# A gated recurrence over gathered rows: padded table rows, statistics in seven sets, and a later place for the last raw rows

### Which function is being tuned?

```python
h = jnp.maximum(_layernorm(x, axis=-1), 0.0)        # x: 6250 x 128
seq = h[col].reshape(n, 32, 128)                    # 32 gathered rows per node
def step(carry, x_t):
    h, c = carry
    gates = x_t @ w_ih.T + h @ w_hh.T + b           # 512 wide
    i, f, g, o = jnp.split(gates, 4, axis=-1)
    c = sigmoid(f) * c + sigmoid(i) * tanh(g)
    h = sigmoid(o) * tanh(c)
    return (h, c), None
return x + h_last @ w_lin.T + b_lin
```

### What was edited?

The table in HBM has 49 * 128 rows, so the last store writes 128 rows and not 106; the load of the last tile of `x` is split into 96 and 10 rows. Statistics come in seven sets with places of their own: one set joins the last tiles of `x` with the first raw ones, and the last raw set is asked for in the third of the first units. The correction of the root takes one operation less. Four buffers hold normed tiles, not two. The tail's indices are scaled at slot 24 of the loop, not ahead of the second set. The raw tiles 36 to 47 are taken four at a time after the first three units, not in one block ahead of them.

```diff
-ROOT_OPS = 6
+TAIL_IDX_SLOT = 24
+LAST_ASKED = 2
+ROOT_OPS = 5
+ROOT_SLOTS = 4
+NORMED = 4
...
-    table = nc.dram_tensor("gate_table", (n_nodes, gates), F32, kind="Internal").ap()
+    table = nc.dram_tensor("gate_table", (n_tiles * P, gates), F32, kind="Internal").ap()
...
-        STAT_CHUNKS = [("x", 0, 4, None), ("x", 4, 12, None), ("x", 12, 24, 0), ("x", 24, 36, 6),
-                       ("first", 0, 12, 12), ("x", 36, 48, 18), ("first", 12, 24, 26), ("first", 24, 36, 41),
-                       ("first", 36, 48, None)]
+        SETS = [[("x", 0, FIRST_TILES)], [("x", FIRST_TILES, 12)], [("x", 12, 24)], [("x", 24, 36)],
+                [("x", 36, 48), ("first", 0, 12)], [("first", 12, 24)], [("first", 24, 36), ("first", 36, 48)]]
+        STARTS = {("x", 12, 24): (0, 3), ("x", 24, 36): (4, 2), ("x", 36, 48): (10, 2), ("first", 0, 12): (16, 2),
+                  ("first", 12, 24): (31, 2), ("first", 24, 36): (45, 2)}
+        SLOT_COUNT = 53
+        ASKED = {c: STARTS[chunks[-1]][0] + (chunks[-1][2] - chunks[-1][1]) // STARTS[chunks[-1]][1] - 1
+                 for c, chunks in enumerate(SETS) if chunks[-1] in STARTS}
...
-        normed = sb("normed", [P, 2, dim])
+        normed = sb("normed", [P, NORMED, dim])
...
-            store_tile(full_tiles, 0, tail)
+            store_tile(full_tiles, 0, P)
...
-            roots_at = {0: 1} | {start + 8: c for c, (*_, start) in enumerate(STAT_CHUNKS) if start is not None}
+            roots_at = {0: 1} | {asked + ROOT_SLOTS // 2: c for c, asked in ASKED.items()}
...
                     if is_split(i, k):
                         round_h(i, k)
+                    if raw_unit(i, k) and k == LAST_ASKED:
+                        take_roots(len(SETS) - 1)
...
-            for t in range(2):
+            for t in range(FIRST_TILES):
                 norm_tile(t)
-            dve.wait_ge(tail_idx_loaded, 16)
-            nc.vector.tensor_scalar(tail_idx[:, :], tail_idx[:, :], ROW, None, ALU.mult).then_inc(tail_idx_scaled, 1)
-            chunk_here(1)
...
+            for slot in range(SLOT_COUNT):
+                t = slot + FIRST_TILES
+                if t < n_tiles:
+                    norm_tile(t)
+                begun = [(chunk, start, n) for chunk, (start, n) in STARTS.items()
+                         if start <= slot < start + (chunk[2] - chunk[1]) // n]
+                for (src, t0, t1), start, n in begun:
+                    if slot == start:
+                        chunk_here(src, t0, t1)
+                    here = range(t0 + n * (slot - start), t0 + n * (slot - start + 1))
+                    for u in here:
+                        row_stats(src, u)
+                    for u in here:
+                        row_moments(src, u)
+                for c, asked in ASKED.items():
+                    if slot == asked:
+                        ask_roots(c)
+                    if slot == asked + ROOT_SLOTS:
+                        take_scales(c)
+                        known_first += sum(u1 - u0 for s, u0, u1 in SETS[c] if s == "first")
+                if not begun:
+                    for f in range(normed_first, min(known_first, normed_first + 2)):
+                        norm_first(f)
+                        normed_first += 1
+                if slot == TAIL_IDX_SLOT:
+                    dve.wait_ge(tail_idx_loaded, 16)
+                    nc.vector.tensor_scalar(tail_idx[:, :], tail_idx[:, :], ROW, None, ALU.mult
+                                            ).then_inc(tail_idx_scaled, 1)
...
-            last_chunk = len(STAT_CHUNKS) - 1
-            chunk_here(last_chunk)
-            for t in range(*STAT_CHUNKS[last_chunk][1:3]):
-                row_stats("first", t)
-            for t in range(*STAT_CHUNKS[last_chunk][1:3]):
-                row_moments("first", t)
-            for op in range(ROOT_OPS + 1):
-                root_op(op, last_chunk)
+            def last_first_rows(r):
+                src, t0, t1 = STAT_CHUNKS[-1]
+                here = range(t0 + TPG * r, min(t0 + TPG * (r + 1), t1))
+                if here:
+                    chunk_here(src, here.start, here.stop)
+                    for u in here:
+                        row_stats(src, u)
+                    for u in here:
+                        row_moments(src, u)
+                    if here.stop == t1:
+                        ask_roots(len(SETS) - 1)
+                if r == LAST_ASKED + 1:
+                    take_scales(len(SETS) - 1)
...
-                        for f in range(normed_first, min(full_tiles, TPG * (raw + 5))):
+                        last_first_rows(raw)
+                        known = known_first if raw <= LAST_ASKED else full_tiles
+                        for f in range(normed_first, min(known, TPG * (raw + 4))):
```

More of the change, by code:

```diff
@@ L103, in sem @@
             return ctx.enter_context(nc.semaphore(name))
-        STAT_CHUNKS = [("x", 0, 4, None), ("x", 4, 12, None), ("x", 12, 24, 0), ("x", 24, 36, 6),
-                       ("first", 0, 12, 12), ("x", 36, 48, 18), ("first", 12, 24, 26), ("first", 24, 36, 41),
-                       ("first", 36, 48, None)]
-        x_col, first_col, chunk_cols = {full_tiles: 0}, {}, []
-        n_cols = 1
[L112 to L118, removed]
+        FIRST_CHUNK = 12
+        SETS = [[("x", 0, FIRST_TILES)], [("x", FIRST_TILES, 12)], [("x", 12, 24)], [("x", 24, 36)],
+                [("x", 36, 48), ("first", 0, 12)], [("first", 12, 24)], [("first", 24, 36), ("first", 36, 48)]]
+        STAT_CHUNKS = [chunk for chunks in SETS for chunk in chunks]
+        STARTS = {("x", 12, 24): (0, 3), ("x", 24, 36): (4, 2), ("x", 36, 48): (10, 2), ("first", 0, 12): (16, 2),
[3 more added lines that the diff above has]
+                 for c, chunks in enumerate(SETS) if chunks[-1] in STARTS}
+        x_col, first_col, set_cols, set_of = {full_tiles: 0}, {}, [], {("x", full_tiles): 0}
+        n_cols = 1
+        for c, chunks in enumerate(SETS):
+            col0 = n_cols if c else 0
+            for src, t0, t1 in chunks:
+                for t in range(t0, t1):
+                    (x_col if src == "x" else first_col)[t] = n_cols + t - t0
+                    set_of[src, t] = c
+                n_cols += t1 - t0
+            set_cols.append(slice(col0, n_cols))
         x_sb = sb("x_sb", [P, n_tiles, dim])
@@ L164, in slot_of @@
             return (sched.full(0, k) - BIG) % SLOTS
-        x_chunks = [(t0, t1) for src, t0, t1, _ in STAT_CHUNKS if src == "x"]
+        x_chunks = [(t0, t1) for src, t0, t1 in STAT_CHUNKS if src == "x"]
         x_loaded = [sem(f"x_loaded{k}") for k in range(len(x_chunks) + 1)]
@@ L189, in lstm_gnn @@
         residual_ready = sem("residual_ready")
-        first_landed = [sem(f"first_landed{k}") for k in range(full_tiles // FIRST_CHUNK)]
+        first_landed = [sem(f"first_landed{r}") for r in range(BIG)]
         first_normed = sem("first_normed")
@@ L263, in _ @@
                                  ).then_inc(idx_loaded[0], 16)
-                    sp.dma_start(x_sb[0:tail, full_tiles, :], x[full_tiles * P:n_nodes, :]
+                    n0, even = full_tiles * P, tail - tail % 16
+                    sp.dma_start(x_sb[0:even, full_tiles, :], x[n0:n0 + even, :]).then_inc(x_loaded[len(x_chunks)], 16)
+                    sp.dma_start(x_sb[even:tail, full_tiles, :], x[n0 + even:n_nodes, :]
                                  ).then_inc(x_loaded[len(x_chunks)], 16)
@@ L351, in _ @@
                     bass.IndirectOffsetOnAxis(ap=step_idx[:, 0, f:f + 1].bitcast(U32), axis=0),
-                ).then_inc(first_landed[f // FIRST_CHUNK], 16)
+                ).then_inc(first_landed[f // TPG], 16)
             for k in range(4):
@@ L401, in transpose_tile @@
                 wait_from_one(pe, feat_ready, t - 1)
-                nc.tensor.transpose(ps[:, 2 + b, 0:n], normed[0:n, b, :], ident[0:n, 0:n]
+                nc.tensor.transpose(ps[:, 2 + b % 2, 0:n], normed[0:n, b, :], ident[0:n, 0:n]
                                     ).then_inc(tile_transposed, 1)
@@ L413, in four_tiles @@
                 for k in range(4):
-                    transpose_tile(4 * c + k + 1, (k + 1) % 2, tail if last and k == 3 else P)
+                    transpose_tile(4 * c + k + 1, (k + 1) % NORMED, tail if last and k == 3 else P)
                     table_tile(4 * c + k, k, P)
@@ L579, in _ @@
             act.dma_start(b_lin_row[:, :], b_lin.rearrange("(a n) -> a n", a=1)).then_inc(biases_loaded, 16)
[L581 to L584, removed]
             def relu_tile(t, n):
@@ L596, in copy_tile, with take_roots @@
                                      ).then_inc(table_row_ready, 1)
+            def take_roots(c):
+                cols = set_cols[c]
+                act.wait_ge(root_step, ROOT_OPS * c + 1)
+                nc.scalar.activation(root[:, cols], var_eps[:, cols], ACT.Sqrt).then_inc(sqrt_done, 1)
             take_roots(0)
             relu_tile(0, P)
```

(73 more changed lines are left out.)

### What did one profiled run look like?

How to read it: one execution, slowest core, us unless ns; L and a number is a source line. 1 busy time by engine, 2 the same in 40 slices (tenths; PEclk the granted TensorE clock), 3 DMA queues, 4 the chain that set the end, 5 groups by cost and what they waited for, 6 DMA issues and landing times.

```text
span 1983.6 us, 41254 instructions
## 1 busy us (share of the span) xinstructions
PE 1888.6 (95%) x11166; PEld 1539.5 (78%) x11166; DVE 1366.7 (69%) x2409; ACT 1419.6 (72%) x2549; POOL 1455.4 (73%) x1543
## 2 busy tenths in 40 slices
PE   5899999999999999999999999999999999999998
PEld 2358788888888888787777887777877778877787
DVE  5787667776676676666666666666666666666665
ACT  3686777777777777777777777777777777777775
POOL 6466777777777777777777777777777777777774
PEclk9999999999999999999999999999999999999999
DMA  7666677777767676677766777777777776776776
GB/s 225 211 196 195 211 216 214 214 214 214 214 215 214 215 213 215 214 213 215 215 213 215 214 215 214 214 215 213 216 213 215 214 214 213 214 214 214 215 224 178
DMA packets 152348, 422.09 MB, mean 213 GB/s; under 512 B 33646, under 2 KB 46370, under 8 KB 152228
## 3 DMA queue, kind: packets, MB, share of 16 engines
q0 software_dynamic: 120656, 393.58, 65.0%
q1 hardware_dynamic: 31422, 27.13, 4.4%
q10 hardware_dynamic: 150, 0.27, 0.1%
HBM read 404.84 MB, written 16.02 MB: 212 GB/s over the span
## 4 chain that ended last, share of the span: by engine, by line
POOL 45%; issue 21%; DVE 15%; ACT 9%; PE 8%; POOLq 1%; SPq 1%; DMA 0%; DVEq 0%; ACTq 0%
POOL rows L384 45%; DVE cell L862 4%; ACT cell L621 4%; DVE input_part L847 4%; DVE h_lo L881 4%; ACT ps L615 4%; PE ps L408 2%; PE ps L514 2%; PE ps L526 1%; PE ps L527 1%; PE ps L528 1%; ACT tanh_c L650 1%; DVE ps L855 1%; DVE ps L876 1%; PE ps L468 0%
## 5 line engine op out<-in xcount | busy, mean ns | idle before, releaser
L384 POOL DMA_INDIRECT rows<-gate_table,step_idx x1488 | 1408.1, 946 | 463.2 <-issue 446.5
L514 PE MATMUL ps<-ident,rows 128*128 128x128 f32 x5952 | 790.9, 274 | 48.7 <-DMA rows<-gate_table,step_idx 33.2
L514 PEld LDWEIGHTS ps<-ident,rows 128*128 128x128 f32 x5952 | 682.6, 141 | 198.8 <-issue 87.9
L615 ACT ACTIVATE ps<-ps,bias_cols 128x512 f32<-128x512 f32 (+1 forms) x1235 | 759.7, 637 | 56.6 <-PE ps L528 46.1
L526 PE MATMUL ps<-h_hi,w_hh_hi 128*128 128x512 f32 x1488 | 653.7, 439 | 0.0
L527 PE MATMUL ps<-h_lo,w_hh_hi 128*128 128x512 f32 x1488 | 589.0, 396 | 0.0
L528 PE MATMUL ps<-h_hi,w_hh_lo 128*128 128x512 f32 x1488 | 586.3, 394 | 0.0
L650 ACT ACTIVATE tanh_c<-cell 128x512 f32<-128x512 f32 (+1 forms) x416 | 252.0, 606 | 433.1 <-DVE cell L862 432.6
L876 DVE TENSOR_TENSOR ps<-ps,tanh_c 128x512 f32<-128x512 f32 x372 | 260.3, 700 | 275.4 <-ACT tanh_c L650 275.4
L855 DVE TENSOR_TENSOR ps<-ps,cell 128x512 f32<-128x512 f32 (+1 forms) x403 | 268.6, 666 | 192.5 <-ACT ps L615 192.5
L528 PEld LDWEIGHTS ps<-h_hi,w_hh_lo 128*128 128x128 f32 x1488 | 280.0, 188 | 69.0
(11 more groups left out here) (57 smaller groups left out, 385.0 us busy)
## 6 DMA issues: line engine op xcount, KB each, us to landing
tail_rows<-gate_table SPq DMA_DIRECT2D x3286, 2.0 KB
rows<-gate_table,step_idx POOLq DMA_INDIRECT x1488, 3.7
gate_table<-rows SPq DMA_DIRECT2D x48, 256.0 KB, 2.4
out<-x_sb SPq DMA_DIRECT2D x12, 256.0 KB
x_sb<-x SPq DMA_DIRECT2D x3, 768.0 KB, 9.4
step_idx<-steps SPq DMA_DIRECT2D x32, 24.5 KB
rows<-x,step_idx POOLq DMA_INDIRECT x48, 3.0
x_sb<-x SPq DMA_DIRECT2D x1, 512.0 KB, 5.6
```

The costliest lines, as they stand in the source:

```text
L384: pool.indirect_dma_start(rows[:, slot, j, :], None, table, bass.IndirectOffsetOnAxis(ap=step_idx[:, s, g * TPG + j:g * TPG + j + 1].bitca ...
L514: last = nc.tensor.matmul(ps[:, base + q, j * P:j * P + m], src[:, q * hid:(q + 1) * hid], ident[0:m, 0:m], start=(j == 0), stop=first_ste ...
L615: return nc.scalar.activation(bank, bank, ACT.Sigmoid, bias=bias_cols[:, q:q + 1])
```

### What were the times without the change?

| | before |
|---|---|
| median of three runs | 1986.03 us (1984.12 to 1989.78) |
| profiled execution, its own time | 1985.45 us |
| span of the profiled execution | 1983.6 us |
| PE / PEld busy | 1888.6 / 1539.5 us |
| DVE / ACT / POOL busy | 1366.7 / 1419.6 / 1455.4 us |
| gathers from the table (POOL, 1488) | 1408.1 us busy, 463.2 us idle before them, 446.5 of it issue |

### Did it help?

Run time stayed within half a per cent, down by 0.25%.

| | before | after |
|---|---|---|
| median | 1985.87 us (15 runs, beside those of after) | 1980.93 us (1978.49 to 1982.17, 15 runs) |
| ratio, 95% interval | | 0.9975 [0.9968, 0.9982] |
| profiled execution, its own time / span | 1985.45 / 1983.6 us | 1980.9 / 1979.1 us |
| first gather from the table | 89.31 us | 67.56 us |
| first cell of the first-step units (DVE) | 92.43 us | 69.81 us |

The forecast was 1968 us, between 1961 and 1976, so a gain of 18 us. The change is faster by 4.9 us, about a quarter of that, and inside the 0.3% to which the forecast gave a chance of 0.03. The rows of the table say where the rest went: at the first cell the changed kernel is 22.6 us ahead, at the first recurrent unit only 4.1 us.

The account below looks back on a forecast made before the run. The bound was taken to be a run-in: table building, then twelve first-step units, before units fed by GpSimd's gathers; the end moves with the recurrent units' start. Gains 7 + 10 + 6 less 5 make 18 us: 1968 us, between 1961 and 1976.

Parts of the forecast that it names:

- the statistics spread over them: First-step units: spreading the statistics was to cost a further 1 us, counted against the gain.
- the late root: Last square root inside the first-step units: two table loads of about 1.3 us and a wait across engines, costing 4 us.
- the index wait: Table phase: VectorE stood 8.18 us for the tail's indices before the second set of statistics; about 7 us were to go.
- the table's rate: Table phase: four normed buffers and roots four slots ahead were to bring 10 of 14 us, through more matmuls per 10 us.
- the waits around the roots: First units: waits of 3.22 us on VectorE and 5.94 us on ScalarE, about 6 us of them on the path.
- raw gathers and stores pressed into one stretch: Table phase, strongest way to the other side: stores delayed, table length kept, late root and slower TensorE clock; 1992 us, slower 0.01.
- The early gathers: After the padded last store: raw gathers, ending near 67 us, hold the queue, so the store's sooner landing becomes stall.
- a slower clock: TensorE after the late root, in the 1992 us case: a slower clock, given no size of its own.

### Why was the prediction wrong?

**The main cause.** The change was forecast to bring 18 us by a faster table phase, and brought 4.9 us, because its last line shortens by one unit the lead in the first-step units, that is how many units ahead VectorE norms the raw rows that TensorE will transpose. Put back in the changed kernel, that lead gives 1968.9 us in place of 1980.9 us; taken from the kernel before, it makes 1999.35 us of 1985.4 us. So the one bound costs 12 to 14 us in either kernel; from the first cell to the first recurrent unit it is 12.5 us (57.4 against 44.9) in the changed kernel and 12.3 us (51.2 against 38.9) in the kernel before. The rest of the change alone is worth 16.5 us (1985.4 to 1968.9), near what was forecast for all of it.

**The step that failed** is the list of what stands against the gain. It held the last square root, now taken inside the first-step units, and the statistics spread over them, 5 us together, and nothing else; the bound that went from `raw + 5` to `raw + 4` stood in the diff and was put at nothing. The runs showed 12 to 14 us for it.

**How so small a bound costs so much.** With the longer lead VectorE norms in unit r the rows of unit r + 4, and TensorE finds them ready. With the shorter one it norms those of unit r + 3, and the order of the instructions closes a ring. TensorE issues the transposes of unit r + 3 ahead of the products of unit r + 2; VectorE reaches the next norm only behind a cell that needs those products. The chain of waits of the changed kernel shows one turn of the ring (start us, us, what):

```profile
114.38 0.66 PE ps L458 x4
115.04 0.86 PE ps L469 x2
115.90 0.87 PE ps L472 x2
116.77 0.02 issue
116.80 0.67 ACT ps L627
117.47 0.02 issue
117.49 0.69 DVE cell L863
118.18 0.60 DVE h_lo L899
118.78 1.03 DVE rows L753 x4
119.81 0.04 issue
119.86 0.66 PE ps L458 x4
```

Transposes, two products, an activation, cell, low part of h, norm, and the next transposes: 5.48 us from 114.38 to 119.86, and each step waits for the one before it. In this turn no engine was busy for more than 3.61 of the 5.48 us (TensorE 3.24, VectorE 3.61, ScalarE 2.96). In the kernel before the chain stays on VectorE through such a unit:

```profile
107.36 0.60 DVE cell L845
107.96 0.60 DVE h_lo L881
108.55 1.02 DVE rows L741 x4
109.58 0.61 DVE ps L876
110.19 0.59 DVE first_feat L818
110.77 0.60 DVE cell L845
```

One unit takes 3.41 us here (107.36 to 110.77), which is VectorE's own work, and TensorE and ScalarE run beside it. VectorE has the same work in these units of both kernels; only what it waits for differs. With the longer lead the way from one norm back to VectorE ends two units later, not one. By the turn above (an estimate) that asks for half of 5.48 us a unit, 2.74 us, which is less than VectorE's own 3.41 us, so the ring no longer sets the pace.

**TensorE's clock made it dearer.** TensorE stood 7.18 us, until 89.43 us, for rows whose scales hung on the late root. Behind that the changed kernel was granted 0.67 of its full clock over 90 to 100 us, and 0.81 over 89.4 to 127.3 us. With the longer lead the standing was as long (7.23 us), but the grant was 0.88 in 90 to 100 us and 1.00 in the 20 us behind it. At the lower of the two levels (1.2 GHz) two matmuls of L469 took 1.71 us, at the upper (2.4 GHz) 0.86 us; a turn of the ring that began at the lower level took 7.05 us (107.33 to 114.38). No run separates the clock from the ring. An estimate from the two chains: the matmul groups on the changed kernel's chain from 89.43 to 127.36 us took 6.7 us more than the same groups at the upper level, with the longer lead 1.5 us more. So about 5 of the 12.6 us between their first recurrent units would be the clock's, and about 7 the ring's own.

**What was right.** The forecast took 7 us for the index wait, 10 us for the table's rate and 6 us for the waits around the roots, 23 us at the first cell; measured are 22.6 us (92.43 to 69.81). The parts share it differently: the last row of the table was copied 18.1 us earlier (82.16 to 64.11), 1 us more than the first two terms, and the way from there to the first cell fell by 4.6 us, not 6. The waits for roots that VectorE had in the table phase, 8.1 us in 20 to 82 us, became 0.5 us. That the sum came out at the first cell is in part luck: the statistics of the last 12 raw tiles, 3.2 us of VectorE (84.75 to 87.96 us before), no longer stand ahead of the first cell but behind it. The forecast's fear that raw gathers and stores pressed into one stretch would hold the table up came true only slightly: ScalarE's row copies waited 2.6 us for stores from 50 to 65 us.

**The late root**, the last square root taken inside the first-step units, was put at 4 us, with 1 us more for the statistics. With the longer lead, first cell to first recurrent unit takes 44.9 us (69.70 to 114.60) against 38.9 us before, so all that changed in these units, save the lead, costs 6.0 us. The split was off: on the chain the statistics take three times 1.07 us, 3.2 us in all, which leaves about 3 us for the root. The timeline of the changed kernel shows the root itself:

```profile
79.41 1.28 ACT L612 ACT_TABLE_LOAD   x1
...
81.84 0.22 ACT L612 ACTIVATE root<-var_eps 128x24 f32<-128x24 f32 x1 [1.16 <-DVE var_eps L719]
82.09 1.28 ACT L627 ACT_TABLE_LOAD   x1
...
83.38 0.66 ACT L627 ACTIVATE ps<-ps,bias_cols 128x512 f32<-128x512 f32 x1
...
84.62 0.70 DVE L894 TENSOR_TENSOR ps<-ps,tanh_c 128x512 f32<-128x512 f32 x1 [2.81 <-ACT tanh_c L662]
```

The first load ends before the variance is there; the second lies in the way of the sigmoid. Taking both loads out, by a copy for the root, saved 2.4 us with the longer lead (1968.9 to 1966.5 us); with the shorter one it was 2.1 us, inside the spread of the runs. The Trainium skill, ScalarE: Activation LUTs, section What ACT_TABLE_LOAD costs, gives about 1.28 us for a load and 1.38 us more for a drain. The load agrees with the trace; of the drain nothing shows here, for the second load begins 0.03 us behind the root's end and the sigmoid 0.01 us behind the load's.

**The early gathers** did become a wait, as forecast. GpSimd began with the table 21.75 us earlier (89.31 to 67.56) and then stood 17.8 us for slots that held raw rows. From the last row's copy to the first gather went 7.2 us before and 3.5 us in the changed kernel, where the padded store was not tried alone; GpSimd waited only the last 1.1 us of it, having issued raw gathers until then. The end followed the first recurrent unit, not the first gather. TensorE's first transposes of that unit stand, in this order, in the kernel before, in the changed kernel, in the changed kernel with the longer lead, and in the kernel before with the shorter lead at:

```profile
131.33 1.04 PE L514 MATMUL ps<-ident,rows 128*128 128x128 f32 x8
127.20 1.04 PE L530 MATMUL ps<-ident,rows 128*128 128x128 f32 x8
114.60 1.04 PE L530 MATMUL ps<-ident,rows 128*128 128x128 f32 x8
144.64 1.04 PE L514 MATMUL ps<-ident,rows 128*128 128x128 f32 x8
```

Against the kernel before that is 4.1 us earlier in the changed kernel, whose time fell by 4.9 us; 16.7 us and 16.5 us with the longer lead; and 13.3 us later, with 13.9 us more, where the kernel before got the shorter lead.

### What carries over to other kernels?

Where one engine prepares work for another some units ahead, that distance is a number to price like a buffer count: read which later instruction of the first engine depends on what the second does with it. If the way comes back to the first engine, one unit less of lead turns overlapping engines into a ring, here 5.48 us a unit in place of 3.41 us, and 7.05 us where TensorE's clock had fallen. In a profile the sign is a stretch in which no engine is full and each waits for another; and when a change shortens one phase and the total hardly falls, compare the times at the phase borders first, as they show in which phase the gain was lost.

### What did the runs show of the hardware that was not expected?

A stretch of waits between engines lowered TensorE's clock with no change in TensorE's own work. Over 89.4 to 127.3 us of the changed kernel it was granted 0.81, with a copy in place of the late root 0.90. With the longer lead it was 0.95 over 90 to 114 us, and 1.00 over the same stretch with the longer lead and no table loads inside the units. The forecast had named a slower clock only as what the late root might bring.

The clock fell behind a standing of 2.24 us too. TensorE was busy without a gap at 1.00 from 101.5 to 105.1 us, stood 2.24 us for normed rows, and went on at 0.50 from 107.33 us. Behind the next standing of 2.24 us, at 114.38 us, it had 1.00. The windows of the changed kernel (stretch and length, busy time of PE, PEld, DVE, ACT and POOL, granted clock, DMA share, GB/s):

```profile
101.50:105.10 3.60, 3.60 (x12) 1.52 (x10) 3.08 (x6) 3.19 (x6) 1.70 (x2) 1.00 0.72 218
107.33:110.50 3.17, 3.17 (x7) 1.92 (x8) 1.25 (x2) 0.30 (x1) 0.00 (x0) 0.50 0.02 4
114.38:119.86 5.48, 3.24 (x11) 1.46 (x11) 3.61 (x9) 2.96 (x5) 0.00 (x0) 1.00 0.00 0
```
